# Ranks of the nodes by half of the comparisons, with column sums on TensorE, and a later scan of target scores

**Profile.** The page is one execution under the profiler, slowest core; times in us unless marked ns, Lnnn a source line. Parts: engine busy times, 40 slices in busy tenths (PEclk is TensorE's granted clock), DMA queues, the critical chain, the costliest instruction groups (busy, mean ns, idle before and its releaser), DMA issues. The chain is left out here.

```text
span 8457.3 us, 106425 instructions
## 1 busy us (share of the span) xinstructions
PE 5443.1 (64%) x18898; PEld 3403.4 (40%) x18898; DVE 5453.1 (64%) x11295; ACT 3222.1 (38%) x10925; POOL 4484.2 (53%) x4386
## 2 busy tenths in 40 slices
PE   5425737888888834647777776377466665566664
PEld 4313314444444423214444444266344444344443
DVE  8428797888888864558989888365345554333332
ACT  1002415666666622438878787344000000000000
POOL 0160006666666523217777776322577776677774
PEclk9976868999999965768989998698788887788887
DMA  2151317777777755237777777421344446344445
GB/s 81 30 180 64 105 41 253 238 241 244 244 239 244 226 178 165 88 118 236 245 239 246 241 242 219 117 67 59 95 131 144 142 143 116 101 133 135 137 136 92
DMA packets 483040, 1351.98 MB, mean 160 GB/s; under 512 B 128663, under 2 KB 223035, under 8 KB 482074
## 3 DMA queue, kind: packets, MB, share of 16 engines
q0 software_dynamic: 238272, 838.09, 34.3%
q1 hardware_dynamic: 210156, 443.65, 15.5%
q10 hardware_dynamic: 34316, 67.14, 2.4%
HBM read 1133.35 MB, written 546.45 MB: 199 GB/s over the span
## 5 line engine op out<-in xcount | busy, mean ns | idle before, releaser
L1161 POOL DMA_INDIRECT rows_e<-bundle,unit_src x1856 | 1765.7, 951 | 649.6 <-issue 541.5
L1182 PE MATMUL acc_e<-rows_e,hot_e 128*128 128x256 f32 x3712 | 1194.5, 470 | 919.0 <-DMA rows_e<-bundle,unit_src 741.0
L579 POOL DMA_INDIRECT rows_e<-table,unit_src x928 | 1028.2, 1108 | 1087.5 <-PE acc_e L768 458.3
L938 POOL DMA_INDIRECT rows_e<-table,unit_src x928 | 1149.6, 1239 | 695.7 <-POOLq L237 310.8
L768 PE MATMUL acc_e<-rows_e,hot_e 128*128 128x512 f32 (+1 forms) x3712 | 1344.4, 512 | 175.6 <-DVE rows_e L750 99.8
L1182 PEld LDWEIGHTS acc_e<-rows_e,hot_e 128*128 128x128 f32 x3712 | 807.4, 232 | 1275.1 <-issue 602.6
L757 ACT ACTIVATE rows_e<-rows_e 128x64 f32<-128x64 f32 x4640 | 1118.9, 333 | 1.9
L768 PEld LDWEIGHTS acc_e<-rows_e,hot_e 128*128 128x128 f32 x3712 | 699.9, 196 | 748.8 <-issue 605.1
L1024 ACT ACTIVATE rows_e<-rows_e 128x64 f32<-128x64 f32 x3712 | 920.0, 333 | 3.8
L1191 DVE SCALAR_TENSOR_TENSOR sums_e<-sums_e,unit_keep,acc_e 128x256 f32<-128x256 f32 x928 | 443.4, 478 | 716.8 <-PE acc_e L1182 709.9
L2256 ACT ACTIVATE turned_f<-turn_f 128x512 f32<-128x512 f32 x98 | 58.5, 597 | 1880.1 <-PE turn_f L2254 1821.4
(11 more groups left out here) (436 smaller groups left out, 8576.5 us busy)
## 6 DMA issues: line engine op xcount, KB each, us to landing
bc<-bc_rows SPq DMA_DIRECT2D x226, 896.0 KB, 4.9
summed<-sums_e SPq DMA_DIRECT2D x464, 390.0 KB
bundle<-sums_e SPq DMA_DIRECT2D x928, 128.0 KB
summed<-sums_e SPq DMA_DIRECT2D x464, 130.5 KB
given_f<-bundle ACTq DMA_DIRECT2D x98, 384.0 KB
rows_e<-table,unit_src POOLq DMA_INDIRECT x1856, 5.0
rows_e<-bundle,unit_src POOLq DMA_INDIRECT x1856, 2.8
summed<-zeros POOLq DMA_DIRECT2D x50, 390.0 KB, 21.7
```

What stands on the lines that cost most here:

```text
L579: pool.indirect_dma_start(self.rows[:, v, e, :], None, table, bass.IndirectOffsetOnAxis(unit_src[:, u, e:e + 1], 0)).then_inc(self.landed[ ...
L938: pool.indirect_dma_start(self.rows[:, v, e, :], None, self.tab, bass.IndirectOffsetOnAxis(unit_src[:, u, e:e + 1], 0)).then_inc(self.land ...
L1161: pool.indirect_dma_start(self.rows[:, v, e, :], None, self.tab, bass.IndirectOffsetOnAxis(unit_src[:, u, e:e + 1], 0)).then_inc(self.land ...
L1182: mm = pe.matmul(self.acc[:, v % 2, 0:D], self.hot[:, v % self.SUMS, e, :], self.rows[:, v, e, :], start=(e == 0), stop=(e == 1))
```

**Timings so far.**

| | before |
|---|---|
| median of 3 runs | 8467.5 us (8461.83 to 8474.04) |
| the profiled execution: its time, its span | 8459.14 us, 8457.3 us |
| PE, DVE, ACT, POOL busy | 64%, 64%, 38%, 53% of the span |
| mean granted TensorE clock | 0.844 |

**Task.**

```python
# L0, for each of three layers l: scores by edge need the target's score a1[:, edge_dst]
a1 = jnp.einsum('hnd,hd->hn', ft, attn_l[l])
a2 = jnp.einsum('hnd,hd->hn', ft, attn_r[l])
s = jax.nn.leaky_relu(a1[:, edge_dst] + a2[:, edge_src], negative_slope=LEAKY_SLOPE)
...
# L1: the order of the nodes in its scan over time
deg = jax.ops.segment_sum(jnp.ones((src.shape[0],), x.dtype), src, num_segments=n)
perm = jnp.argsort(deg + deg_noise, stable=True)
inv = jnp.argsort(perm)
y = _mamba(x[perm], ...)
h_attn = _layer_norm(x + y[inv], ln_global_g, ln_global_b)
```

**Modification.** A block's keys are now compared only with the keys of its own and the later blocks, in pieces of at most 25 blocks (73 pieces in all). The row sum of a comparison gives what the block's nodes gain from these; the 0/1 results, kept in three buffers, are also summed by column on TensorE (1176 products of 128x128 by one column, into `later_ps`), which gives how many earlier nodes are smaller than each later one. The rank is 128 t plus the row sums minus the column sums. Before piece n > 2, VectorE waits until the column sums of piece n - 3 are done. In the counting, the first step of `draw_own` (scatters and first gathers) is put ahead of the groups, and its other steps are put after the groups from the 54th on, one to a group, and after the last group. Each turn of the lanes now takes two steps of `all_beside`, not three.

```diff
--- before.py
+++ after.py
@@ -371,7 +371,7 @@
                 chain.dma(sp, lambda: sp.dma_start(noise[:, 0:T - 1], a["node_vec"][0:(T - 1) * P].rearrange("(t p) -> p t", p=P)),
                           lambda: sp.dma_start(noise[0:TAIL, T - 1:T], a["node_vec"][(T - 1) * P:N].rearrange("(p o) -> p o", o=1)))
 
-        def rank_nodes(noise):
+        def rank_nodes(noise, later_ps):
 
             with ExitStack() as local:
                 lsb = maker(local, "sb")
@@ -383,28 +383,49 @@
                 with nc.allow_non_contiguous_dma(reason="a vector by node onto the partitions"):
                     chain.dma(sp, lambda: sp.dma_start(key_row.rearrange("(t p) -> p t", p=P), key[:, :]))
                 keys = lsb("keys", [P, NP])
-                junk = lsb("junk", [P, NP], BF16)
+                HALF = -(-T // 2)
+                junk = lsb("junk", [P, 3, HALF * P], BF16)
+                pieces = [(t, q, min(q + HALF, T)) for t in range(T) for q in range(t, T, HALF)]
                 eq = lsb("eq", [P, P])
                 tri_low = lsb("tri_low", [P, P])
-                parts = lsb("parts", [P, T, 4])
+                one, zero = lsb("one", [P, 1], BF16), lsb("zero", [P, P], BF16)
+                parts = lsb("parts", [P, T, 3])
                 rank_f = lsb("rank_f", [P, T])
+                compared, added_up = sem("compared"), sem("added_up")
                 chain.dma(sp, lambda: sp.dma_start(keys[:, :], key_row.partition_broadcast(P)))
-                chain.step(dve, lambda: dve.memset(parts[:, :, :], 0.0))
-                chain.step(dve, lambda: dve.tensor_scalar(tri_low[:, :], iota[:, :], lane[:, 0:1], None, ALU.is_lt))
-
+                chain.apart((dve, lambda: dve.memset(one[:, :], 1.0)), (dve, lambda: dve.memset(zero[:, :], 0.0)),
+                            (dve, lambda: dve.memset(parts[:, :, :], 0.0)),
+                            (dve, lambda: dve.tensor_scalar(tri_low[:, :], iota[:, :], lane[:, 0:1], None, ALU.is_lt)))
+                chain.step(pe, lambda: pe.matmul(later_ps, zero[:, :], zero[:, 0:T], start=True, stop=False, skip_group_check=True))
+                chain.wait(dve)
+
+                def column_sums(n):
+
+                    pe.wait_ge(compared, n + 1)
+                    t, q0, q1 = pieces[n]
+                    for q in range(max(q0, t + 1), q1):
+                        mm = pe.matmul(later_ps[:, q:q + 1], junk[:, n % 3, (q - q0) * P:(q - q0 + 1) * P], one[:, :],
+                                       start=False, stop=False, skip_group_check=True)
+                    mm.then_inc(added_up, 1)
 
                 yield
-                for t in range(T):
+                for n, (t, q0, q1) in enumerate(pieces):
+                    own = key[:, t:t + 1]
+                    if n > 2:
+                        dve.wait_ge(added_up, n - 2)
+                    dve.tensor_scalar(junk[:, n % 3, 0:(q1 - q0) * P], keys[:, q0 * P:q1 * P], own, None, ALU.is_lt, ALU.add,
+                                      accum_out=parts[:, t, int(q0 > t):int(q0 > t) + 1]).then_inc(compared, 1)
+                    if q0 == t:
+                        chain.step(dve, lambda: dve.scalar_tensor_tensor(eq[:, :], keys[:, t * P:(t + 1) * P], own, tri_low[:, :],
+                                                                         ALU.is_equal, ALU.mult, accum_out=parts[:, t, 2:3]))
+                    if n:
+                        column_sums(n - 1)
                     yield
-                    own = key[:, t:t + 1]
-                    if t:
-                        chain.step(dve, lambda: dve.tensor_scalar(junk[:, 0:t * P], keys[:, 0:t * P], own, None, ALU.is_le,
-                                                                  ALU.add, accum_out=parts[:, t, 0:1]))
-                    chain.step(dve, lambda: dve.tensor_scalar(junk[:, t * P:NP], keys[:, t * P:NP], own, None, ALU.is_lt,
-                                                              ALU.add, accum_out=parts[:, t, 1:2]))
-                    chain.step(dve, lambda: dve.scalar_tensor_tensor(eq[:, :], keys[:, t * P:(t + 1) * P], own, tri_low[:, :],
-                                                                     ALU.is_equal, ALU.mult, accum_out=parts[:, t, 2:3]))
+                dve.wait_ge(compared, len(pieces))
                 chain.step(dve, lambda: dve.tensor_reduce(rank_f[:, :], parts[:, :, :], AX, ALU.add))
+                chain.step(dve, lambda: dve.scalar_tensor_tensor(rank_f[:, :], iota[:, 0:T], float(P), rank_f[:, :], ALU.mult, ALU.add))
+                dve.wait_ge(added_up, len(pieces) - 1)
+                chain.step(dve, lambda: dve.tensor_tensor(rank_f[:, :], rank_f[:, :], later_ps, ALU.subtract))
                 chain.step(dve, lambda: dve.tensor_copy(rank_i[:, :], rank_f[:, :]))
 
 
@@ -1595,7 +1616,7 @@
                 hn = isb("hn", [P, 2, L, 2, P])
                 tab_ps = ips("tab_ps", [P, 2, L, 2, D])
                 own_ps = ips("own_ps0", [P, 4, P])
-                count_ps = ips("counts_src", [P, T])
+                count_ps = ips("counts_src", [P, 2 * T])
                 pair = [lanes[0], lanes[2]]
 
                 row_stored, rows_stored = [sem(f"row_stored_{k}") for k in range(2)], [0, 0]
@@ -1629,19 +1650,21 @@
                     clear_all()
                     with ExitStack() as counting:
                         own_steps = draw_own(counting, 0, L * H, score_at, own0, own_ps)
-                        sources = NodeCount(counting, "src", src_pad, count_ps[:, :], 4)
+                        sources = NodeCount(counting, "src", src_pad, count_ps[:, 0:T], 4)
                         sources.open()
+                        next(own_steps)
                         for n in range(NodeCount.GROUPS):
                             sources.one_hots(n, n % 4)
                             sources.products(n, n % 4)
-                            next(own_steps, None)
+                            if n > NodeCount.GROUPS // 2:
+                                next(own_steps, None)
                             yield
                         for _ in own_steps:
                             yield
                         sources.close(count_out)
-                    yield from rank_nodes(noise)
-
-                in_lanes(pair, table_stage, 1, all_beside(), 3, blocks=range(T))
+                    yield from rank_nodes(noise, count_ps[:, T:2 * T])
+
+                in_lanes(pair, table_stage, 1, all_beside(), 2, blocks=range(T))
                 pool.wait_ge(emptied, 16 * (3 * T + 1))
                 for k in range(2):
                     sp.wait_ge(row_stored[k], 32 * rows_stored[k])
```

**Predicted.** VectorE was taken to bind the stage's end alone with its comparisons, TensorE the counting; 160 us plus 12 minus 15, about 157 us off the end, gave 8310 us, range 8265 to 8370.

**Effect.** The kernel now needs 1.7% less time.

The changed kernel takes 8325.5 us (median of four runs, 8321.9 to 8335.5), against 8470.8 us for the kernel before in the same comparison: 145 us less, ratio 0.983, 95% interval 0.9813 to 0.9847. The profiled execution took 8326.51 us, its span is 8324.7 us.

A forecast was written before the change was run, and what follows sets the result against it.

The forecast's parts named there:

- The ranks: Ranking on VectorE: 97 comparisons become 73 over about half the columns, 206 us instead of 364, about 160 us less.
- 15 us more of waits for column sums: Ranking: VectorE may wait for column sums that stand behind table products on TensorE, costing 15 us.
- The column sums on TensorE: Ranking: 1176 column sums go to TensorE and take 60 to 120 us, beside VectorE's work.
- The counting: Counting before the ranks: TensorE binds, ranks start near 885 instead of 897; 12 us gained, most of the scan's wait stays.
- 160 + 12 - 15, about 157 us off the end: End of the stage: 160 us from shorter ranking plus 12 from counting, minus 15 of column-sum waits, about 157 us less.
- the 38 of the prediction: Counting: about 38 of 49 table blocks now precede the rank, against some 19 before.
- The way to a slower end that it named: Table on TensorE: its clock stays low under the new load, blocks take 15 us, end near 1450 us, 8650 in all.

**Why the prediction came out right, and where its sum was wrong.**

The prediction was 8310 us, within 8265 to 8370, from 157 us off the end of the stage; measured were 8325.5 us, 145 us less than before. The main cause of the gain is the one it named: VectorE bound the end of the stage with 364 us of comparisons, and half of them, summed both ways, take 194 us. But this gain reaches the end only because the later scan and the two steps of side work a turn put more blocks of the table of L0 ahead of the ranks (the scan of the target scores has its steps in the second half of the counting now; a turn moves each lane's block on by a step and then puts the side work). With the shorter ranks alone the kernel was 43 us slower than before; with the later scan and two steps a turn alone it was 22 us faster; together they give 145.

- The ranks. Predicted: 206 us instead of 364, and 15 us more of waits for column sums. Measured: 196 us from the first comparison to the ranks' last instruction (a cast), waits of 7.9 us included. The sizes per column and per comparison, read from the shortest and the longest one, held (a comparison of 3200 columns took 3.54 us). The 206 was still some 18 us too long: it adds the reads of the row sums, 122 of some 82 ns, and in the trace these start together with the instruction that follows (both at 883.08 us, say), and the instruction behind a comparison starts some 0.08 us before that is shown to end.
- The column sums on TensorE. Predicted: 60 to 120 us, beside VectorE's work. Measured: 39.0 us busy. The busy time was the smaller part of their cost. In TensorE's queue they stand between the table blocks, and each waits for its comparison: 79.2 us in all. What they cost was the pace of the table: 12 blocks while the ranks were made (879.4 to 1073.8 us), one every 16 us, where before five came in 40 us. That is the time of the comparisons put between them: six to a block, each 2.7 us (196 us over 73). With the shorter ranks alone, where nine stood to a block, 8 blocks came in 196 us. No run left the column sums out, so their price is read from the timeline.
- The counting. Predicted: TensorE binds there, the ranks start near 885 instead of 897, and most of VectorE's 118.7 us of waiting for the gathered begins of the scan is not given back. Measured: they start at 879.6. From 716 to 846 us TensorE was busy for 97.4 and VectorE for 43.9 of 130 us, and VectorE waited 71.0 us for TensorE's transposes. With the later scan and two steps a turn, but all comparisons kept, the ranks ended 12 us earlier, as forecast. Beside the shorter ranks, however, the later scan is worth far more: with the scan put early again, all else as changed, the next stage started 116 us later. Scan steps that share turns with the first groups again put fewer table blocks ahead of the ranks (141 steps, not 193), and VectorE waits 116.3 us for the begins.
- The step that failed is the sum, "160 + 12 - 15, about 157 us off the end" (shorter comparisons, an earlier start, waits for column sums): it took the ranks to end the stage still. They ended 186 us earlier, more than forecast, but five table blocks stood behind the last column sum and ended the stage 38 us later than the ranks would have (186 - 148). Two misses, 29 us of too little gain and 38 us of a new end, nearly cancelled: 157 + 29 - 38 = 148 us at the start of the next stage, and 145 in the whole. That the forecast came within 12 us of the measured gain is luck to this extent; the rest, a few us, is within what the unchanged stages vary by.
- Why the blocks were missed: each of the two lanes takes a block every six turns, not every five as the description of the kernel before has it. By the code a block takes four turns of its lane, and two turns pass before the next begins. So a block goes out every three turns, with two steps of side work a turn six steps a block, and the 193 steps before the first piece (one of the 73 comparisons) bring 32 blocks, not the 38 of the prediction. Of the 17 left, 12 stand among the 73 pieces and five behind them. With a block every five steps, as counted, the 11 left would all have stood among the pieces; the prediction did not ask when the table ends.
- The way to a slower end that it named, TensorE kept at its low clock with blocks of 15 us, did not come: in the 40 us windows from 895 to 1055 us the granted clock averaged 0.66 to 0.70, much as in the stretch of the kernel before that it took for a warning (0.67), but a block took TensorE 5.4 to 8.5 us there. The 15 us were too high besides: in the block at 879.40 the weight loads start 0.85 us apart at first, 0.43 later, so 12 products wholly at the low clock (1.2 GHz) would take some 10 us, an estimate from these. The way that can make this kernel slower is another: a table put too late. With the shorter ranks alone, 25 blocks followed the ranks and took some 208 us.

That the table's blocks ended the stage was shown by moving them: with about five blocks more put into the 34 us in which TensorE waits for the keys to be stored and loaded, the last table product started before the ranks were done, and the next stage started 21.6 us earlier. In all seven traces the next stage starts 9 to 11 us after the later of the ranks' last cast and the last table product's start.

**What to carry to other kernels.**

Before moving work from a binding engine to one with idle time, look at what else stands in that engine's queue: work that waits for the binding engine holds back everything put behind it, and its waits, here 79 us, can take more of that engine's time than its 39 us of work. When the last finisher of a stage is made faster, work out the end of the second one under the new order, by counting how many of its pieces are put before, among and after the moved work; parts that do nothing or harm alone can be what makes another part pay.

**What the runs showed of the hardware that I had not expected.**

A product of 128x128 by one column, each with a new weight load, is shown with 165 ns, yet runs of them go far quicker. TensorE's timeline of the kernel after, where the first comparisons had been done:

```profile
879.40 7.61 PE L1628 MATMUL tab_ps<-wt,hn 128*128 128x512 f32 x12
886.84 1.34 PE L407 MATMUL counts_src<-one,junk 128*128 128x1 bf16 x48
888.05 5.40 PE L1628 MATMUL tab_ps<-wt,hn 128*128 128x512 f32 x12
```

48 of them took 1.34 us, 28 ns each, weight loads included. That is why 1176 cost 39 us and not the 60 to 120 that I had taken from the count products. The same lines show what idle time does to TensorE: the block at 879.40, after 34 us of waiting for the keys at a granted clock of 0.50 (1.2 GHz), took 7.61 us for 12 products, and the next one 5.40.

The wait for the keys is mostly the store, not the load: the store of 6272 keys by single numbers, 25 KB, was issued at 846.9 us and the load that waits for it at 868.0, 21 us later; the load of 3.2 MB onto all partitions took 10.8 us (the first VectorE instruction behind it starts at 878.9). The trace counts 6304 DMA packets of under 512 bytes from 846 to 890 us, about as many as there are keys.
